# A four-block network: negative maxima moved into the turned queries, and a new order of VectorE and GpSimd work in the windowed attention

### What does this kernel compute?

```python
x = _layernorm(x + _L0_attn_ref(x, ...))      # one head
x = _layernorm(x + _L0_ffn_ref(x, ...))       # gqa: 16 query heads, 4 key heads, causal, gate, then experts
x = _layernorm(x + _L1_attn_ref(x, ...))      # mha: 16 heads, rotary, softmax(q k^T / sqrt(8)) v
x = _layernorm(x + _L1_ffn_ref(x, ...))       # win, twice, each layer followed by a feed-forward part

# win, per layer
q = l2norm(q) * qs;  k = l2norm(k) * ksc
q = q * cos * scale + rotate_half(q) * sin * scale
k = k * cos / scale + rotate_half(k) * sin / scale
attn = softmax(where(mask, -max, q k^T))      # a block of 64 and the block before it
x = x + (attn @ v) @ wo
```

### What was edited?

In gqa and mha the turned maxima are moved by four DMAs for each sequence from `m_t` into two rows of the turned queries (rows 48 and 49 of each half of 64), and the same columns of the key rows are set to 1.0, so that the turned score matmul adds the maximum itself; the two `pick` matmuls of each head go. The turned scores run 4 heads behind the scores instead of 2, and the work at the heads is moved by one to three heads. The copy of the turned keys goes from VectorE to ScalarE. VectorE takes the values out of the projection four heads later than queries and keys.

In win VectorE multiplies queries and keys by their cosines, and GpSimd begins its sine products for a sequence only when the key cosine is done. The norms move from the end of a step to the next one, behind the maxima and ahead of the scaling.

```diff
-LAG = 2
+LAG = 4
+TOP_ROWS = slice(48, 50)
...
+            def move_tops(s):
...
+                sp.wait_ge(sem["mt_copied"], s.n + 1)
+                for c in range(2):
+                    for low in range(2):
+                        at, row = ROWS * c + low * HEADS // 2, ROWS * c + TOP_ROWS.start + low
+                        sp.dma_start(q_t[s.slot][row:row + 1, :, :], m_t[s.slot][at:at + HEADS // 2, :])\
+                          .then_inc(m_moved[s.slot], 16)
...
                 if a is not None:
-                    pe.matmul(out_t[:, 0:S], pick, m, start=True, stop=False)
+                    pe.matmul(out_t[:, 0:S], ka[:, 0:P], qa, start=True, stop=not gated)
...
                 if a is not None:
-                    pe.matmul(late, pick, m[:, from_q], start=False, stop=False)
-                    pe.matmul(out_t[:, 0:S], ka[:, 0:P], qa, start=False, stop=False)
-                    last_t = pe.matmul(late, ka[:, P:S], qa[:, from_q], start=False, stop=not gated)
+                    last_t = pe.matmul(late, ka[:, P:S], qa[:, from_q], start=not gated, stop=not gated)
...
-                            pe.wait_ge(sem["mt_copied"], a.n + 1)
+                            pe.wait_ge(m_moved[a.slot], a.turn * 64 + 64)
...
+            def take_keys(s, t):
+                act.wait_ge(sem["kt_done"], s.n * 2 + (t + 1))
+                act.copy(k_t[s.slot][:, :, t * P:(t + 1) * P],
...
+                if slot == 14:
+                    take_keys(s, 0)
+                if slot == 15:
+                    take_keys(s, 1)
...
+            dve.memset(k_rows[:, :, TOP_ROWS], 1.0)
...
             def rotate(s, c):
                 pool.wait_ge(sem["qk"[c] + "_raw"], s.n * 2 + 2)
+                if c == 0:
+                    pool.wait_ge(sem["k_cos_ready"], s.n + 1)
                 times_sin(c)
-                if c == 0:
-                    wait_count(pool, sem["q_ready"], s.n)
-                    times_cos(pool, 0)
                 pool.drain()
-                if c == 1:
-                    pool.wait_ge(sem["k_cos_ready"], s.n + 1)
...
                 if do_scores:
+                    norms(s)
                     scale(s, 0)
                     scale(s, 1)
                 if front:
-                    turn_k(s + 1)
+                    turn(s + 1, 0)
+                    turn(s + 1, 1)
...
-                if front:
-                    norms(s + 1)
```

More of the change, by code:

```diff
@@ L406, in many_head_attention @@
         front_bf = [f[:, :].bitcast(BF16) for f in front]
-        names = ("xt_done xt_copied x_ms_ready x_rms_ready qkv_done qkv_taken squared head_rms_ready "
+        names = ("xt_done xt_copied x_ms_ready x_rms_ready qkv_done qkv_taken v_taken squared head_rms_ready "
                  "q_high_ready k_high_ready q_rest_ready k_rest_ready q_mid_ready k_mid_ready q_low_ready k_low_ready "
@@ L414, in many_head_attention @@
         x_loaded = [room.sem(f"x_loaded{r}") for r in range(3)]
+        m_moved = [room.sem(f"m_moved{r}") for r in range(3)]
         next_weights = Ahead(room, ahead)
@@ L456, in _ @@
                     load(s)
+                    move_tops(s - 3)
             for n in range(n_seq - 2, n_seq):
@@ L461, in _ @@
                 load(Step(0, n))
+                move_tops(Step(0, n - 3))
+            for n in range(n_seq - 3, n_seq):
+                move_tops(Step(0, n))
             next_weights.wait(sp)
@@ L509, in both_scores @@
                     qa, ka, out_t = q_t[a.slot][half, ht // 2, :], k_t[a.slot][half, kgroup(ht), :], ps_st[u % 2]
-                    pick, m = consts["pick"][half, ht // 2, :], m_t[a.slot][half, :]
                     late, from_q = (out_t[:, S:3 * P], slice(P, S)) if gated else (out_t[:, S:2 * S], slice(0, S))
@@ L556, in turn_outputs @@
                 if has_front:
-                    pe.wait_ge(sem["qkv_taken"], s.n + 4)
+                    pe.wait_ge(sem["v_taken"], s.n + 4)
                 else:
@@ L590, in begin @@
                     project_qkv(s)
-                if slot == 11:
+                if slot == 12:
                     if after_finish:
@@ L597, in begin @@
                     turn_rows(s, 1, q_rows)
-                if slot == 12:
+                if slot == 13:
                     turn_rows(s, 0, k_rows)
-                if slot == 13:
+                if slot == 14:
                     turn_rows(s, 1, k_rows)
@@ L624, in step @@
                             turn_m(s - 1)
[L625 to L628, removed]
+                    if finish and h in (1, 5):
+                        weigh_values(s - 2, 2 + h // 4)
+                    if attend and h in (9, 13):
+                        if h == 9 and finish:
                             pe.wait_ge(sem["ot_copied"], (s - 1).n)
-                        weigh_values(s - 1, (h - 7) // 4)
+                        weigh_values(s - 1, (h - 9) // 4)
                     if finish:
-                        if h == 4:
+                        if h == 7:
                             turn_outputs(s - 2, do_front)
-                        if h == (5 if gated else 6):
+                        if h == (8 if gated else 9):
                             turn_attn(s - 2)
-                        if h == 6 and gated:
+                        if h == 9 and gated:
                             gate_logits(s - 2)
-                        if h == 9:
+                        if h == 11:
                             project_out(s - 2)
@@ L662, in take_queries @@
                    .then_inc(sem["qt_copied"], 1)
+            def take_keys(s, t):
+                act.wait_ge(sem["kt_done"], s.n * 2 + (t + 1))
+                act.copy(k_t[s.slot][:, :, t * P:(t + 1) * P],
+                         front_bf[t][:, 0:NK // 2 * P].rearrange("p (j c) -> p j c", c=P))\
+                   .then_inc(sem["kt_copied"], 1)
             def take_m(s):
@@ L735, in step @@
                     if finish:
-                        if h == 2:
+                        if h == 5:
                             take_outputs(s - 2)
-                        if h == (5 if gated else 6):
+                        if h == (8 if gated else 9):
                             take_attn(s - 2)
-                        if h == 6 and gated:
+                        if h == 9 and gated:
                             gate_tanh(s - 2)
@@ L828, in _, with take_qk @@
             cos, sin = consts["cos"], consts["sin"]
-            def take_qkv(s):
+            def take_qk(s):
                 if gated:
@@ L835, in take_qkv, with take_v @@
                     dve.wait_ge(sem["qkv_done"], s.n * 2 + (t + 1))
-                    if t == 0 and not (isinstance(s.n, int) and s.n < 3):
-                        dve.wait_ge(sem["pv_done"], (s - 2).n * QUADS)
                     made = qk[:, t * NQK:(t + 1) * NQK, :].rearrange("p h d -> p (h d)")
+                    if gated:
+                        last = dve.scalar_tensor_tensor(made, front[t][:, 0:NQK * HD], x_rms[:, t:t + 1],
+                                                        w["b_qkv"][:, 0:NQK * HD], ALU.mult, ALU.add)
+                    else:
+                        last = dve.tensor_copy(made, front[t][:, 0:NQK * HD])
+                last.then_inc(sem["qkv_taken"], 1)
+            def take_v(s):
+                if not (isinstance(s.n, int) and s.n < 3):
+                    dve.wait_ge(sem["pv_done"], (s - 2).n * QUADS)
+                for t in range(TILES):
                     v_made = v_ext[s.slot][:, t, :, 0:HD]
@@ L841, in take_qkv @@
                     if gated:
-                        dve.scalar_tensor_tensor(made, front[t][:, 0:NQK * HD], x_rms[:, t:t + 1],
-                                                 w["b_qkv"][:, 0:NQK * HD], ALU.mult, ALU.add)
                         last = dve.scalar_tensor_tensor(
@@ L847, in take_qkv @@
                     else:
-                        dve.tensor_copy(made, front[t][:, 0:NQK * HD])
                         last = dve.tensor_copy(v_made, v_from)
-                last.then_inc(sem["qkv_taken"], 1)
+                last.then_inc(sem["v_taken"], 1)
             def norm_heads(s, part):
@@ L872, in copy_mid @@
                 last.then_inc(sem[f"{kind}_mid_ready"], 1)
[L874 to L878, removed]
             def begin(s, slot):
                 if slot == 2:
-                    take_qkv(s)
+                    take_qk(s)
+                if slot == 6:
+                    take_v(s)
                 if slot == 3:
@@ L896, in begin @@
                     copy_mid(s, k_rows, rest_k, (1, 5), "k")
[L897 to L900, removed]
             def split_max(s):
@@ L971, in step @@
                     if finish:
-                        if h == 4:
+                        if h == 7:
                             normalise(s - 2)
-                        if h == 7 and gated:
+                        if h == 10 and gated:
                             gate(s - 2)
-                        if h == 9:
```

(13 more changed lines are left out.)

### Where does the old version spend its time?

The page is one execution under the profiler, slowest core; times in us unless marked ns, Lnnn a source line. Parts: engine busy times, 40 slices in busy tenths (PEclk is TensorE's granted clock), DMA queues, the critical chain, the costliest instruction groups (busy, mean ns, idle before and its releaser), DMA issues. The chain is left out here.

```text
span 3897.5 us, 100282 instructions
## 1 busy us (share of the span) xinstructions
PE 3238.9 (83%) x35677; PEld 2045.0 (52%) x35677; DVE 2833.2 (73%) x7053; ACT 1966.8 (50%) x4030; POOL 1704.7 (44%) x1604
## 2 busy tenths in 40 slices
PE   6588888888778399898968888888696888888878
PEld 5445555554555155555535556555463555555544
DVE  6777777775443588888858888888466888888767
ACT  4446666665434166666644555555233555555422
POOL 1233333332645433333326566656124665665434
PEclk9889999999689599999989999999898999999989
DMA  2210000000122100000001110010111101000011
GB/s 81 83 56 6 5 5 5 5 4 1 49 69 80 38 8 7 5 7 7 3 17 24 24 25 22 22 27 20 32 30 28 23 22 27 22 22 22 19 38 49
DMA packets 171478, 101.23 MB, mean 26 GB/s; under 512 B 81306, under 2 KB 154572, under 8 KB 171340
## 3 DMA queue, kind: packets, MB, share of 16 engines
q1 hardware_dynamic: 167244, 91.02, 9.1%
q0 software_dynamic: 4096, 8.40, 0.8%
HBM read 34.23 MB, written 20.45 MB: 14 GB/s over the span
## 5 line engine op out<-in xcount | busy, mean ns | idle before, releaser
L2281 POOL TENSOR_TENSOR win_swapped<-win_raw,win_w_sin 128x512 f32<-128x512 f32 x256 | 380.0, 1505 | 466.2 <-ACT win_raw L2201 466.2
L917 DVE TENSOR_REDUCE mha_neg_top<-mha_ps_s 128x2 f32<-128x512 f32 x512 | 340.9, 687 | 82.9 <-PE mha_ps_s L520 81.8
L2002 PE MATMUL win_bank<-win_w_w_qkv,win_h_t 128*128 128x512 f32 x768 | 395.5, 638 | 3.4 <-ACT win_h_t L2194 2.0
L733 ACT ACTIVATE gqa_probs<-gqa_ps_st 128x384 f32<-128x384 f32 x512 | 249.2, 494 | 221.2 <-PE gqa_ps_st L535 218.5
L2293 POOL TENSOR_TENSOR win_turned<-win_turned,win_swapped 128x1024 f32<-128x1024 f32 x128 | 349.4, 2729 | 23.8 <-issue 16.7
L733 ACT ACTIVATE mha_probs<-mha_ps_st 128x512 f32<-128x512 f32 x512 | 290.9, 602 | 128.0 <-PE mha_ps_st L526 127.7
L2326 DVE TENSOR_TENSOR win_scaled<-win_turned,win_inv_norm 128x1024 f32<-128x1024 f32 x128 | 287.1, 2243 | 24.9 <-issue 24.5
L914 DVE TENSOR_REDUCE gqa_neg_top<-gqa_ps_s 128x1 f32<-128x128 f32 x512 | 146.4, 286 | 137.3 <-PE gqa_ps_s L531 136.0
L2201 ACT COPY win_raw<-win_bank 128x512 f32<-128x512 f32 x256 | 149.4, 585 | 190.2 <-PE win_bank L2002 177.2
L2272 DVE TENSOR_TENSOR win_turned<-win_raw,win_w_cos 128x1024 f32<-128x1024 f32 x64 | 198.3, 3098 | 36.5 <-ACT win_raw L2201 26.6
L915 DVE TENSOR_REDUCE gqa_neg_top<-gqa_ps_s 128x1 f32<-128x256 f32 x512 | 211.9, 414 | 0.0
(11 more groups left out here) (352 smaller groups left out, 9572.4 us busy)
## 6 DMA issues: line engine op xcount, KB each, us to landing
win_v_ext<-win_v_ext SPq DMA_DIRECT2D x64, 260.0 KB, 3.4
win_v_ext<-win_v_ext SPq DMA_DIRECT2D x64, 130.0 KB, 3.3
moe_rows_in<-in_const_zeros SPq DMA_DIRECT2D x20, 256.0 KB
moe_xs<-moe_rows_in SPq DMA_DIRECT2D x20, 256.0 KB
moe_rows_out<-moe_y SPq DMA_DIRECT2D x20, 256.0 KB
sha_x_in<-in_x SPq DMA_DIRECT2D x32, 128.0 KB, 2.1
net_x_res<-in_x SPq DMA_DIRECT2D x32, 128.0 KB, 2.2
gqa_x_in<-net_x_res SPq DMA_DIRECT2D x32, 128.0 KB, 2.0
```

The source lines that it names most:

```text
L733: act.activation(probs[:, (u ^ 1) % 8, 0:n_cols], ps_st[u % 2][:, 0:n_cols], ACT.Exp, scale=scale)\
L917: last = dve.tensor_reduce(neg_top[:, :, h:h + 1], ps_s[h % 2][:, :].rearrange("p (t c) -> p t c", t=TILES), AX_X, ALU.max, negate=True)
L2002: pe.matmul(bank[t][:, :], h_t[:, t * P:(t + 1) * P], w_qkv[:, c, :], start=True, stop=True).then_inc(sem[done], 1)
L2281: pool.tensor_tensor(b[:, :, :, a:a + LD // 2], x[:, :, :, other:other + LD // 2], sin[c][:, :, a:a + LD // 2].unsqueeze(2).broadcast_to(h ...
```

### What were the times without the change?

| | |
|---|---|
| time, median of 3 | 3898.13 us (3893.54 to 3900.64) |
| profiled execution, its time and its span | 3899.32 us, 3897.5 us |
| busy: PE, DVE, ACT, POOL | 83%, 73%, 50%, 44% of the span |
| win, DVE L2272, key cosine, 128x1024 | 64 of them, 3098 ns mean |
| win, POOL L2272, query cosine, 128x1024 | 64 of them, 2387 ns mean |
| win, DVE L2326, scaling, 128x1024 | 128 of them, 2243 ns mean |
| mha, DVE L917, negative maximum of a head | 512 of them, 687 ns mean |
| start of the first and last mha score matmul | 1330.0 us, 1982.2 us |

### Did it help?

Change in run time: +0.34%.

The changed kernel takes 3912.79 us (3905.35 to 3915.18) against 3899.05 us, a ratio of 1.0034 (95% interval 1.0021 to 1.0047): 14 us slower, little but clear of the noise. Behind the small difference stand two large ones.

| stage | before | after | difference |
|---|---|---|---|
| gqa | 194.9 to 936.4: 741.5 us | 195.9 to 1043.9: 848.0 us | +106.5 us |
| mha | 1330.0 to 1982.2: 652.2 us | 1439.1 to 2154.3: 715.2 us | +63.1 us |
| win, both layers | 2052.9 to 3694.9: 1642.0 us | 2223.5 to 3703.8: 1480.3 us | -161.7 us |

What follows compares the result with a forecast made beforehand. TensorE was taken to bound the steps where the change acts, VectorE close behind. From 3898 us, 140 us came off in win and 64 us in mha and gqa: 3694 us, range 3610 to 3790 us.

Steps and rivals of the forecast that it cites:

- The waits of TensorE in the windowed attention vanish: In win, TensorE's two stops a step for VectorE (1.5 and about 0.7 us) go: 2.2 us in 64 steps, 140 us.
- GpSimd's late start just suffices: In win, GpSimd starting only behind both cosines has about half a step left, which just suffices.
- The two attentions gain 1.0 us a step, net of all that was moved: In mha and gqa, dropping the pick matmuls gains 1.0 us a step net over 64 steps, 64 us.
- The four DMAs may hold TensorE by a microsecond at the fifth head: In mha and gqa, the DMAs between turned maxima and fifth head may hold TensorE there by a microsecond.
- ScalarE's key copies only take away from the gain: In mha and gqa, two added key copies cost ScalarE about 2 us on 13.60 busy of 20, reducing the picks' gain.
- The strongest way to the other side: Late DMAs hold TensorE some 4 us at the fifth head; GpSimd's later rotation delays win's scaling: 3960 us; slower 0.10.
- the picks' 3.7 and 2.6 us: Pick matmuls delay turned scores 0.23 us a head: up to 3.7 us a step in mha, about 2.6 in gqa.

### Why was the prediction wrong?

The prediction was 3694 us, the measured time 3912.79 us against 3899.05 us before. The main cause: in the two 16-head attentions (gqa, then mha) the new schedule puts new waits into TensorE's steps, in gqa 2.0 us for the values that VectorE takes late and 1.3 us for the turned keys that ScalarE now copies last, in mha 2.3 us for those keys. Behind these gaps its clock falls from 2.4 to 1.2 GHz, in each of 29 steps of gqa and in 20 of some 30 of mha. With both waits shortened, the changed kernel took 3759.19 us, 154 us less. With the waits left and only filled with useless matmuls, it took 3815.64 us, 97 us less, with the clock at 1.00 and 0.98 in the two stages instead of 0.87 and 0.94. So the clock is some 97 us of the loss. The other 80 us or so, against the kernel with the new order of the windowed attention alone, lie in the waits themselves and in the rest of the moved work; the runs don't tell these apart.

The whole sum, by runs: the new order of the windowed attention alone gave 3736.27 us, 162 us less than before (3898.31 us beside it); the new schedule on top of it, with the pick matmuls kept, 3975.02 us, 239 us more; taking the picks out, 3912.79 us, 62 us less.

- **The waits of TensorE in the windowed attention vanish, 2.2 us in each of 64 steps, 140 us: right.** Both are gone from the trace, a step went from 22.9 to 20.5 us, and the stage is 162 us shorter, some 20 us more than forecast. The way was as forecast: VectorE's scalings take 1.2 instead of 2.2 us on average and its cosines 1.2 instead of 3.1 us, because GpSimd is idle while they run. No run tells what the moved norms gave from what GpSimd's later start gave. The Trainium skill's "SBUF — State Buffer", section "SBUF: two separate sides", says that VectorE's instructions with two SBUF inputs and GpSimd's lock each other out for a whole instruction; the trace agrees in kind, by these numbers.
- **GpSimd's late start just suffices: right, with room.** It sits idle for 10.4 us of a step, and no wait for it appears.
- **The two attentions gain 1.0 us a step, net of all that was moved, 64 us: this term failed.** They lost 106.5 and 63.1 us, 170 us together. That the pick matmuls, put back in the new schedule (with the DMAs for the maxima out), cost 62 us is chance and doesn't bear the term out: the key copies, which the term had taken off, are in both kernels, and by the lengths of the stages it is 11 us in gqa, where the clock was higher with the picks than without, and 53 us in mha, where it was lower. The points on the key copies, the later places and the clock say where the term went wrong.
- **The four DMAs may hold TensorE by a microsecond at the fifth head: right.** TensorE waited for them for 29.8 us in 28 of some 29 steps of gqa, and for 11.2 us in 10 of those of mha.
- **ScalarE's key copies only take away from the gain, by about 2 us of work on a ScalarE that is busy 13.60 of 20 us: here it failed.** Room on an engine was read as room in the order. The second copy ends last in the step, and the next step's first scores wait for it: TensorE waited 67.4/29 = 2.3 us in each step of mha and 37.3/29 = 1.3 us in gqa. With only the second of the two key copies given back to VectorE the kernel took 3818.30 us, 94 us less, and mha's clock came back to 0.98.
- **The later places of the other work were not priced at all: this failed too.** In gqa VectorE now takes the values out of the projection behind parts of the head norms, and TensorE, which turns the outputs next, waits for that, 57.8/29 = 2.0 us a step. With the values taken one head earlier alone, the kernel took 3874.44 us, 38 us less.
- **The clock was left out of the sum.** Before, TensorE was busy 599 of 670 us in gqa and the granted clock was 1.00; matmuls were taken out, gaps put in, and the prediction kept costing the rest at full clock. At 0.87 over 780 us and 0.94 over 670 us, the stretches at half clock are 0.26 x 780 + 0.12 x 670 = 283 us, and half of that, 142 us, is the most that the clock can have cost in them; filling the gaps gave back 97 us. The Trainium skill's "TensorE: Matmul & The Clock Gate", section "HAM oscillation — how this bites in real kernels", tells of a kernel whose waits bring the clock down in every turn of its loop, and counts half of the time at the low clock as lost; the traces here agree in kind, with half as the bound from above: 142 us by it, 97 us given back.
- **The strongest way to the other side, late DMAs together with a late rotation on GpSimd, is not what happened.** The DMAs held TensorE about 1 us and not 4, and in the windowed attention nothing waited for GpSimd; the time came out slower through two waits that this way didn't name. Its 3960 us don't follow from its own figures either: 4 us instead of the picks' 3.7 and 2.6 us over 32 steps each and 1 us in 64 win steps are 118 us, so about 4016 us.

What stays open: with both waits shortened the kernel is still 23 us above the one with the new order in win alone, though the picks are out, worth 62 us. Some 85 us of the schedule's 239 us therefore lie elsewhere (a rough figure, as the 62 us were measured at a lower clock). mha is then 29 us shorter than before the change and gqa 36 us longer. What the trace of that run shows in gqa is waits of TensorE for the normalised outputs, 7.4 us in all before the change, and for the DMAs, none before, and a clock of 0.97; no run takes these away.

```profile
PE gqa_front L581 <- DVE gqa_attn L957: 43.0, 28, 1.6
PE gqa_ps_s L529 <- DMA gqa_q_t<-gqa_m_t: 27.1, 28, 1.0
```

### What carries over to other kernels?

A change that takes matmuls out and moves other work to make room for them is two changes: price the moved work by what waits for it where it lands, above all at the end of a step, and not by the busy share of the engine that gets it. Look at the granted clock of the stage first: where it drops behind a gap of TensorE, as here, the gap can cost more than it lasts, and filling it with useless matmuls is a quick test of how much. An order of the windowed attention that keeps GpSimd's work off the stretch in which VectorE does its two-input operations, and moves the norms out of the way of the maxima, was worth 162 us here.

### What did the runs show of the hardware that was not expected?

- The clock falls after the gap, not in it. In a step of mha TensorE was without work for 2.3 us, busy again at the full clock for about a microsecond and a half, and then had 1.2 GHz for some three, in a stretch without a break. In a step of gqa it had waited 2.0 us, and the clock fell some two later, to 1.2 GHz for ten.
- More matmuls made the kernel faster: 35,022 instead of 33,610 in the trace, 97 us less, where the added ones stood in the gaps. Two more matmuls for each head, spread over the step, gave a clock of 0.92 in both stages (0.87 and 0.94 without them) and made it 62 us slower.
- Two gaps don't add up: in gqa, taking away either of two waits gave 23 and 27 us, both together 70 us, although other waits grew in their place.
